# Another order of the work ahead of the batch loop, and an earlier place in the queue for five weight loads

## The chip, the cores and the metric

The kernel runs on one core of one Trainium2 chip. The metric is the device time of one execution in microseconds (us). Before the change the median of three runs is 1703.29 us (1701.52 to 1703.66).

## What is computed

The input is `x` of 16 batches x 256 tokens x 256 features, with a context of the same shape. Two residual blocks follow each other:

```python
x = x + xattn(layernorm(x), ctx)       # 16 heads of 64: q, k, v projections, softmax, Wo, bo
x = x + ffn(layernorm(x))              # ffn: h = x + self_attention(ln1(x)), 16 heads of 16,
                                       #      h + moe(ln2(h)): top 2 of 8 experts, 256 -> 1024 -> 256
```

All is float32. The experts have a capacity, so each token gets a rank within its expert, and tokens beyond the capacity are dropped.

## The kernel before

**Two parts.** The first part goes over the 16 batches in a loop that is software-pipelined by hand: body `i` works on batch `i` of the cross attention, on batch `i + 1` of its projections, and on batches `i - 1` to `i - 3` of the later stages. The second part goes over the experts. The change touches neither loop, only the straight code ahead of the first one, which the text calls the head. In the sources it is what is called with `i = -1`.

**What the head does.** It prepares batch 0. The tokens are normalized (`lnx_stats`, `lnx_apply`, and `rsqrt` on GpSimd between the two) and transposed on TensorE (`pe_T`: T0 for the tokens, T1 for the context). The projection weights Wq, Wk and Wv are loaded and split into a high and a low half (`split_hi`, `split_lo`), because each product of the projections is three matmuls of such halves (`three`, L357 to L359). Then follow ten projections in all: q0 to q3 and k0 to k3 (two heads' pairs each: 12 matmuls of 256 columns) and v00 and v10 (half of the heads for each half of the tokens: 6 matmuls of 512 columns). The loop's first body makes the other two, v01 and v11. X0 and X1 are the scores of the first two head pairs (`pe_X1`, 8 matmuls, L441); VectorE takes their row maxima (`x_max`, L1223), ScalarE their exponentials with the row sums (`x_exp`, L912), VectorE the reciprocals of the sums (`x_rec`, L1239), and GpSimd multiplies the probabilities by them (`norm_p`, L1699). The loop begins on TensorE with the transposes of the first pair's probabilities (`pe_XT(0, 0)`, L485).

**Banks.** All projections go through two PSUM banks, "dense 0" and "dense 1". Which bank a job uses is fixed by its place in the list `DENSE`: T0, q0, k0, q1, k1, q2, k3 and v00 use bank 0, T1, v10, k2 and q3 use bank 1. A job waits until the job before it on its bank has been copied out: `wait_dense`. The q and v jobs are copied out by ScalarE (`q` L879, `v` L888), the k jobs by VectorE (`k`, L1215). `HEAD` is the order of the jobs in the head; the wait values are counted from it.

**Engines and queues.** Each engine executes its instructions in the written order, and waits are written by hand on semaphores. All loads and stores of the head go through the queue of SyncE (SP), in order, with waits of SP's own between them. SP loads `x` and `ctx` of batch 0, the three projection weights, two bias vectors, `x` of batch 1, and then eleven small vectors and tables (`small`, counted by `ld_small`). Then SP waits for `pool_rest` (memsets on GpSimd) and `spare_ready` (one VectorE instruction at L1403 in the head), stores two slot tables and some zero rows, and then loads five weights on one semaphore `ld_self`: the output weights Wo and swo, and the self attention's swq, swk and swv. The next batches' loads follow.

**First body.** In the loop's first body TensorE has one extra job, `pe_biases` (L644, L647): the value biases times the output weights. It waits for all of `ld_self`. `xb_bias` on GpSimd needs its result later. `pe_T(0, 1)` needs the context of batch 1, which is loaded by SP behind the five weights.

Of the kernel before, what the change touches and what calls it, by code (L numbers as in the profile page):

```python
# [44 lines left out]
def xattn_moe(nc, x, ctx, Wq, bq, Wk, bk, Wv, bv, Wo, bo, swq, sbq, swk, sbk, swv, sbv, swo, sbo,  # L45
# [23 lines left out]
    with whole:  # L69
# [240 lines left out]
        HI_JOBS = ("T0", "T1", "P2q", "P2k")  # L310
        dbank = {job: n % 2 for n, (job, _) in enumerate(DENSE)}
        HEAD = ("T0", "T1", "q0", "k0", "q2", "q1", "v10", "k1", "k2", "q3", "v00", "k3")
        D_USE = [Uses(DENSE[k::2], [job for job in HEAD if dbank[job] == k]) for k in range(2)]
        D_HI = [Uses([u for u in DENSE[k::2] if u[0] in HI_JOBS]) for k in range(2)]
        ST_USE = Uses([("X0", 0), ("Y0", -2), ("X1", 0), ("Y1", -2), ("X2", 0), ("Y2", -2), ("X3", 0), ("Y3", -2),
# [87 lines left out]
        def pe_qk(pe, i, kind, n):  # L403
            b, job = i + 1, f"{kind}{n}"
            if not has(b):
                return
            wait_dense(pe, job, i)
            if n == 0:
                pe.wait_ge(*is_free("T0" if kind == "q" else "T1", i))
                if first(b):  # L410
                    pe.wait_ge(w_lo, 1 if kind == "q" else 2)
            pe_project(pe, job, *((Wqs, zT) if kind == "q" else (Wks, cT)), 2 * n)

        def pe_v(pe, i, n, half):
            b, job = i + 1 - half, f"v{n}{half}"
            if not has(b):
                return
            wait_dense(pe, job, i)
            if first(b):
                pe.wait_ge(w_lo, 3)  # L420
            for k in range(KD):
                last = three(pe, dense(job)[:, :], cT, Wvs, lambda m: m[:, k, n * P:(n + 1) * P],
                             lambda m: m[:, k, half * 512:(half + 1) * 512], k == 0, k == KD - 1)
            last.then_inc(dense_full[dbank[job]], 1)
# [297 lines left out]
        def _(pe):  # L722
# [2 lines left out]
            pe_T(pe, -1, 1)  # L725
            pe_qk(pe, -1, "q", 0)
            pe_qk(pe, -1, "k", 0)
            pe_qk(pe, -1, "q", 2)
            pe_X1(pe, -1, 0)
            pe_qk(pe, -1, "q", 1)  # L730
            pe_v(pe, -1, 1, 0)
            pe_X1(pe, -1, 1)
            pe_qk(pe, -1, "k", 1)
            pe_qk(pe, -1, "k", 2)
            pe_qk(pe, -1, "q", 3)
            pe_v(pe, -1, 0, 0)
            pe_qk(pe, -1, "k", 3)

            def body(i):
                pe_XT(pe, i, 0)  # L740
# [117 lines left out]
        def _(act):  # L858
# [123 lines left out]
            split_hi([1, 2])  # L982
            act.wait_ge(bq_scaled, 1)
            q(-1, 0)
            q(-1, 2)
            x_exp(-1, 0)
            q(-1, 1)
            v(-1, 1, 0)
            x_exp(-1, 1)
            act.wait_ge(ld_small, 16 * SMALL)  # L990
            q(-1, 3)
            v(-1, 0, 0)
# [131 lines left out]
        def _(dve):  # L1124
# [225 lines left out]
            def ranks(b, part):  # L1350
# [40 lines left out]
            split_lo([2])  # L1391
            k(-1, 0)
            x_max(-1, 0)
            x_rec(-1, 0)
            x_max(-1, 1)
            k(-1, 1)
            lnx_stats(1)
            x_rec(-1, 1)
            lnx_apply(1)
            k(-1, 2)  # L1400
            dve.wait_ge(ld_small, 16 * SMALL)
            dve.wait_ge(pool_rest, 1)
            dve.tensor_scalar(spare_ids, spare_ids, SPARE - 1, T, ALU.bitwise_and, ALU.bitwise_or)\  # L1403
               .then_inc(spare_ready, 1)
            k(-1, 3)

            def body(i):
                xt_out(i, 0)
# [200 lines left out]
        def _(pool):  # L1609
# [97 lines left out]
            def body(i):  # L1707
# [15 lines left out]
                rs("n2", i - 2)  # L1723
                base(i - 2)

            rsqrt("x", 1)
            norm_p(-1, 0)
            norm_p(-1, 1)
            iterations(pool, body)

# [66 lines left out]
        def _(sp):  # L1797
# [41 lines left out]
                small(dst[:, :], src.rearrange("(k p) -> p k", p=P))  # L1839
            small(wrs[:, :, :], wr.rearrange("(k p) e -> p k e", p=P))  # L1840
            assert count[0] == SMALL, count[0]
            sp.wait_ge(pool_rest, 1)
            sp.wait_ge(spare_ready, 1)
            for a, ids in enumerate((no_ids, spare_ids)):
                sp.dma_start(slot_d[a].rearrange("(p c) a -> p (c a)", p=P), ids).then_inc(zeroed[a], 16)
            sp.dma_start(out[T:T + SPARE, :].rearrange("(t p) d -> p t d", p=P), O2[:, :, :]).then_inc(spare_zeroed, 16)
            for dst, src in ((Wos[:, :, :], Wo.rearrange("h d n -> (h d) n")), (swos[:, :, :], swo),
                             *((m[:, :, :].bitcast(F32), w) for (m, _), w in zip(sw_parts, (swq, swk, swv)))):
                sp.dma_start(dst, by_row(src)).then_inc(ld_self, 16)

            def place_shifts(i, half):
                if not has(i - 1 - half):
# [150 lines left out]
```

## Time and profile before

| | |
|---|---|
| runs | median 1703.29 us, 1701.52 to 1703.66 |
| the profiled execution's own time | 1704.28 us |
| its span | 1702.5 us |
| TensorE (PE) | 12199 matmuls, 92% of the span busy |
| VectorE (DVE) | 60% busy |
| ScalarE (ACT) | 54% busy |
| GpSimd (POOL) | 56% busy |
| mean granted clock of TensorE | 0.957 |

The span runs from the first to the last instruction of the core; the time of the execution is 1.78 us longer. A granted clock of 1.00 is TensorE's upper level, 2.4 GHz, and 0.50 its lower, 1.2 GHz. The head takes the first 45.5 us of the span, up to the first transposes of the loop. In rows of the timeline matmuls are pipelined, so one begins before the one ahead of it ends: the distance between two starts is the pace.

### The profile page before, as it was taken

To read this page: it belongs to the slowest core of one execution; us is meant where nothing else is said; L and a number is where in the kernel's file an instruction comes from. 1 tells how busy PE (TensorE), PEld (TensorE's weight loads), DVE (VectorE), ACT (ScalarE), POOL (GpSimd) and SP (SyncE) were. 2 spreads that over 40 slices of the span, in tenths; PEclk is the share of its full clock that TensorE was granted. 3 is DMA by queue.
4 is the path that set the end of the run, shared out by engine and by line. 5 is a ranking of instruction groups with operands and counts; after the bars stand their busy time and mean duration, and the time that the engine had idled before them with its cause. 6 is when DMAs were issued, how large, how long until landed. Compare 5 with 4: busy or idle time off the path is not lost.

```text
span 1702.5 us, 37091 instructions
## 1 busy us (share of the span) xinstructions
PE 1565.5 (92%) x12199; PEld 1268.9 (75%) x12199; DVE 1019.0 (60%) x2380; ACT 922.0 (54%) x2425; POOL 950.8 (56%) x1018
## 2 busy tenths in 40 slices
PE   5999999999999999999999999988661999999996
PEld 4777777777777777777777777755431999999996
DVE  4455667667676676767667676666434555555542
ACT  3554656556565555656556565553221666666652
POOL 3464545565556555565565556554113678777764
PEclk9999999999999999999999999997655999999998
DMA  4202212123121222212123121222204344444332
GB/s 117 72 16 91 85 42 88 47 73 104 39 83 41 87 71 72 83 41 87 49 69 108 41 73 36 82 79 54 88 26 132 88 97 97 104 99 97 49 45 26
DMA packets 131874, 122.45 MB, mean 72 GB/s; under 512 B 32833, under 2 KB 122817, under 8 KB 131777
## 3 DMA queue, kind: packets, MB, share of 16 engines
q1 hardware_dynamic: 115392, 104.33, 20.3%
q0 software_dynamic: 16384, 16.86, 6.2%
q8 instruction: 57, 0.93, 0.2%
q14 instruction: 41, 0.33, 0.1%
HBM read 69.89 MB, written 42.60 MB: 66 GB/s over the span
## 4 chain that ended last, share of the span: by engine, by line
PE 79%; DVE 8%; issue 4%; ACT 3%; DMA 2%; POOL 1%; SPq 1%; DVEq 0%; ACTq 0%; POOLq 0%
PE dense L357 10%; PE dense L358 8%; PE dense L359 8%; PE dense L566 7%; PE scores L441 6%; PE attn_out L522 5%; PE scoresT L485 4%; PE attn_out L540 3%; PE scoresT L502 3%; DVE self_neg_max L1231 3%; PE attn_out L358 3%; PE attn_out L357 3%; PE attn_out L359 3%; PE scores L460 2%; ACT P_rows L912 2%
## 5 line engine op out<-in xcount | busy, mean ns | idle before, releaser
L1699 POOL TENSOR_SCALAR P_rows<-P_rows,rcx 128x256 f32<-128x256 f32 x512 | 467.4, 929 | 239.9 <-DVE rcx L1239 239.3
L912 ACT ACTIVATE P_rows<-scores,neg_max 128x256 f32<-128x256 f32 x512 | 235.4, 472 | 94.2 <-DVE neg_max L1223 94.2
L1223 DVE TENSOR_REDUCE neg_max<-scores 128x2 f32<-128x512 f32 x256 | 164.8, 686 | 106.7 <-PE scores L441 106.5
L1231 DVE TENSOR_REDUCE self_neg_max<-scores 128x2 f32<-128x512 f32 x256 | 164.1, 683 | 75.6 <-PE scores L460 75.3
L936 ACT ACTIVATE PT<-scoresT 128x512 f32<-128x512 f32 x256 | 138.9, 598 | 53.7 <-PE scoresT L502 52.4
L1570 DVE TENSOR_TENSOR Hl<-hid,Hh 128x512 fp32r<-128x512 f32 x128 | 85.9, 692 | 136.7 <-ACT Hh L1099 136.7
L921 ACT ACTIVATE PT<-scoresT 128x512 f32<-128x512 f32 x128 | 76.8, 600 | 158.6 <-PE scoresT L485 158.6
L1768 POOL DMA_INDIRECT out_rows<-ys,idx x64 | 114.2, 1785 | 48.7 <-DVE ys L1586 30.5
L441 PE MATMUL scores<-KT,QT 64*128 64x256 f32 x1024 | 137.1, 385 | 3.5 <-DVE self_neg_max L1231 1.4
L522 PE MATMUL attn_out<-PT,Vx 128*64 128x256 f32 x1024 | 139.6, 394 | 0.0
L485 PE MATMUL scoresT<-ident,P_rows 128*128 128x128 f32 x1024 | 137.6, 278 | 0.2
L485 PEld LDWEIGHTS scoresT<-ident,P_rows 128*128 128x128 f32 x1024 | 113.7, 141 | 17.5 <-issue 9.3
L566 PE MATMUL dense<-Wo,OT 128*128 128x256 f32 x512 | 123.8, 386 | 0.1
L1663 POOL DMA_INDIRECT slot_tokens<-tok_i,slot_u x64 | 64.8, 1012 | 88.2 <-DVE slot_u L1379 73.1
L566 PEld LDWEIGHTS dense<-Wo,OT 128*128 128x128 f32 x512 | 93.5, 190 | 16.1 <-ACT OT L927 0.5
L912 ACT ACTIVATION_READ_ACCUMULATOR P_rows<-scores,neg_max 128x1 f32 x512 | 103.9, 203 | 0.0
L441 PEld LDWEIGHTS scores<-KT,QT 64*128 64x128 f32 x1024 | 91.3, 188 | 15.7 <-issue 5.9
L1247 DVE COPY PT<-scoresT 128x512 f32<-128x512 f32 x128 | 87.7, 685 | 15.6 <-PE scoresT L485 11.8
L1751 POOL DMA_INDIRECT Xg<-n_rows,idx x64 | 75.2, 1175 | 38.7 <-POOL idx L1748 27.0
L540 PE MATMUL attn_out<-PT,Vs 128*32 128x256 f32 x1024 | 85.1, 416 | 9.4 <-ACT PT L936 9.4
L522 PEld LDWEIGHTS attn_out<-PT,Vx 128*64 128x64 f32 x1024 | 62.4, 136 | 40.3 <-issue 11.5
L357 PE MATMUL dense<-inputs_T,Wq_hi 128*128 128x256 f32 x256 | 80.1, 313 | 10.4 <-DVE inputs_T L1206 5.6
(266 smaller groups left out, 4492.2 us busy)
## 6 DMA issues: line engine op xcount, KB each, us to landing
self_q<-self_q_rows SPq DMA_DIRECT2D x128, 96.0 KB, 2.6
self_k<-self_k_rows SPq DMA_DIRECT2D x128, 96.0 KB, 2.5
self_q_rows<-q_parts_hi SPq DMA_DIRECT2D x64, 128.0 KB
self_k_rows<-k_parts_hi SPq DMA_DIRECT2D x64, 128.0 KB
w1s<-in_L_ffn_w SPq DMA_DIRECT2D x8, 1024.0 KB, 5.3
w2s<-in_L_ffn_w SPq DMA_DIRECT2D x8, 1024.0 KB, 7.9
xt<-in_x SPq DMA_DIRECT2D x16, 256.0 KB, 3.7
ct<-in_ctx SPq DMA_DIRECT2D x16, 256.0 KB, 2.7
```

The source lines that it names most:

```text
L357: pe.matmul(outp, a(lhs[0]), b(rhs[0]), start=start, stop=False)
L358: pe.matmul(outp, a(lhs[1]), b(rhs[0]), start=False, stop=False)
L359: return pe.matmul(outp, a(lhs[0]), b(rhs[1]), start=False, stop=stop)
L441: last = pe.matmul(bank(Sn[s])[:, q, :], QT[rows, t, at], KT[rows, t, :], start=True, stop=True)
L485: last = pe.transpose(Sp[s][:, k * S + q * P:k * S + (q + 1) * P], PN[:, p % 2, s, q, k * P:(k + 1) * P], ident[:, :])
L522: last = pe.matmul(Op[0][rows, 0:S], Vx[:, k, 2 * p + s, :], PT[:, s, k * S:(k + 1) * S], start=k == 0, stop=k == TT - 1)
L566: last = pe.matmul(bank(dense("XOm"))[:, q, :], OT[:, t, q * P:(q + 1) * P], Wos[:, t, :], start=t == 0, stop=t == HT - 1)
L912: last = act.activation(PN[:, r, s, q, :], bank(Sn[s])[:, q, :], ACT.Exp, bias=nm[:, q, h:h + 1], accum_out=den[:, r, 2 * s + q:2 * s + q ...
L936: act.activation(PT[:, 2 + 2 * (u % 2) + s, :], Sp[s][:, :], ACT.Exp, scale=YS).then_inc(scoresT_free[s], 1)
L1223: dve.tensor_reduce(nm[:, :, 2 * t + s], bank(Sn[s]), AX_X, ALU.max, negate=True)\
L1231: dve.tensor_reduce(nmy[:, :, HT * (t // 4) + 4 * s + t % 4], bank(Sn[s]), AX_X, ALU.max, negate=True).then_inc(scores_free[s], 1)
L1699: last = pool.tensor_scalar(PN[:, t % 2, s, q, :], PN[:, t % 2, s, q, :], rcx[:, t % 2, 2 * s + q:2 * s + q + 1], None, ALU.mult)
```

## The change

The order of the jobs in the head is rewritten on every engine. TensorE now takes k1 right behind X0, then k2, X1, k3, v10, q1, q2, q3, v00; before it was q2, X0, q1, v10, X1, k1, k2, q3, v00, k3. ScalarE's and VectorE's orders follow. On VectorE the statistics and the normalization of batch 1 (`lnx_stats(1)`, `lnx_apply(1)`) now stand behind the last copy of a k job. On GpSimd `norm_p(-1, 0)` stands ahead of `rsqrt("x", 1)`. On SP the five loads of `ld_self` now stand right behind the small vectors, ahead of the wait for `pool_rest` and `spare_ready` and of the stores behind that wait. No instruction is added or taken away.

```diff
--- before.py
+++ after.py
@@ -309,7 +309,7 @@
                  ("P2v", -1), ("P3aT", -2), ("XOm", 0), ("P3am", -2)]
         HI_JOBS = ("T0", "T1", "P2q", "P2k")
         dbank = {job: n % 2 for n, (job, _) in enumerate(DENSE)}
-        HEAD = ("T0", "T1", "q0", "k0", "q2", "q1", "v10", "k1", "k2", "q3", "v00", "k3")
+        HEAD = ("T0", "T1", "q0", "k0", "k1", "k2", "k3", "v10", "q1", "q2", "q3", "v00")
         D_USE = [Uses(DENSE[k::2], [job for job in HEAD if dbank[job] == k]) for k in range(2)]
         D_HI = [Uses([u for u in DENSE[k::2] if u[0] in HI_JOBS]) for k in range(2)]
         ST_USE = Uses([("X0", 0), ("Y0", -2), ("X1", 0), ("Y1", -2), ("X2", 0), ("Y2", -2), ("X3", 0), ("Y3", -2),
@@ -725,16 +725,16 @@
             pe_T(pe, -1, 1)
             pe_qk(pe, -1, "q", 0)
             pe_qk(pe, -1, "k", 0)
-            pe_qk(pe, -1, "q", 2)
             pe_X1(pe, -1, 0)
-            pe_qk(pe, -1, "q", 1)
-            pe_v(pe, -1, 1, 0)
-            pe_X1(pe, -1, 1)
             pe_qk(pe, -1, "k", 1)
             pe_qk(pe, -1, "k", 2)
+            pe_X1(pe, -1, 1)
+            pe_qk(pe, -1, "k", 3)
+            pe_v(pe, -1, 1, 0)
+            pe_qk(pe, -1, "q", 1)
+            pe_qk(pe, -1, "q", 2)
             pe_qk(pe, -1, "q", 3)
             pe_v(pe, -1, 0, 0)
-            pe_qk(pe, -1, "k", 3)
 
             def body(i):
                 pe_XT(pe, i, 0)
@@ -982,11 +982,11 @@
             split_hi([1, 2])
             act.wait_ge(bq_scaled, 1)
             q(-1, 0)
+            x_exp(-1, 0)
+            x_exp(-1, 1)
+            v(-1, 1, 0)
+            q(-1, 1)
             q(-1, 2)
-            x_exp(-1, 0)
-            q(-1, 1)
-            v(-1, 1, 0)
-            x_exp(-1, 1)
             act.wait_ge(ld_small, 16 * SMALL)
             q(-1, 3)
             v(-1, 0, 0)
@@ -1391,18 +1391,18 @@
             split_lo([2])
             k(-1, 0)
             x_max(-1, 0)
+            k(-1, 1)
             x_rec(-1, 0)
+            k(-1, 2)
             x_max(-1, 1)
-            k(-1, 1)
+            k(-1, 3)
+            x_rec(-1, 1)
             lnx_stats(1)
-            x_rec(-1, 1)
             lnx_apply(1)
-            k(-1, 2)
             dve.wait_ge(ld_small, 16 * SMALL)
             dve.wait_ge(pool_rest, 1)
             dve.tensor_scalar(spare_ids, spare_ids, SPARE - 1, T, ALU.bitwise_and, ALU.bitwise_or)\
                .then_inc(spare_ready, 1)
-            k(-1, 3)
 
             def body(i):
                 xt_out(i, 0)
@@ -1723,8 +1723,8 @@
                 rs("n2", i - 2)
                 base(i - 2)
 
+            norm_p(-1, 0)
             rsqrt("x", 1)
-            norm_p(-1, 0)
             norm_p(-1, 1)
             iterations(pool, body)
 
@@ -1839,14 +1839,14 @@
                 small(dst[:, :], src.rearrange("(k p) -> p k", p=P))
             small(wrs[:, :, :], wr.rearrange("(k p) e -> p k e", p=P))
             assert count[0] == SMALL, count[0]
+            for dst, src in ((Wos[:, :, :], Wo.rearrange("h d n -> (h d) n")), (swos[:, :, :], swo),
+                             *((m[:, :, :].bitcast(F32), w) for (m, _), w in zip(sw_parts, (swq, swk, swv)))):
+                sp.dma_start(dst, by_row(src)).then_inc(ld_self, 16)
             sp.wait_ge(pool_rest, 1)
             sp.wait_ge(spare_ready, 1)
             for a, ids in enumerate((no_ids, spare_ids)):
                 sp.dma_start(slot_d[a].rearrange("(p c) a -> p (c a)", p=P), ids).then_inc(zeroed[a], 16)
             sp.dma_start(out[T:T + SPARE, :].rearrange("(t p) d -> p t d", p=P), O2[:, :, :]).then_inc(spare_zeroed, 16)
-            for dst, src in ((Wos[:, :, :], Wo.rearrange("h d n -> (h d) n")), (swos[:, :, :], swo),
-                             *((m[:, :, :].bitcast(F32), w) for (m, _), w in zip(sw_parts, (swq, swk, swv)))):
-                sp.dma_start(dst, by_row(src)).then_inc(ld_self, 16)
 
             def place_shifts(i, half):
                 if not has(i - 1 - half):
```

## Rows read from the trace of the kernel before

**Rows 1.** The page: busy time by engine; the chain that ended last, by engine.
```profile
PE 1565.5 (92%) x12199; PEld 1268.9 (75%) x12199; DVE 1019.0 (60%) x2380; ACT 922.0 (54%) x2425; POOL 950.8 (56%) x1018
...
PE 79%; DVE 8%; issue 4%; ACT 3%; DMA 2%; POOL 1%; SPq 1%; DVEq 0%; ACTq 0%; POOLq 0%
```

**Rows 2.** The chain of waits, 30 to 50 us: start us, us, what.
```profile
32.86 0.88 DVE KT L1215 x2
...
33.73 0.67 DVE ln_st L1141 x2
...
35.15 0.73 POOL by_tile L1628
...
36.40 0.55 DVE tn L1152
...
36.95 0.79 DVE KT L1215 x2
```

**Rows 3.** Timeline of PE: start us, us, operation [idle before, what ended it].
```profile
22.52 0.58 PE L357 MATMUL dense<-inputs_T,Wq_hi 128*128 128x256 f32 x1 [0.97 <-DVE KT L1215]
...
25.38 1.74 PE L441 MATMUL scores<-KT,QT 64*128 64x256 f32 x8
...
27.05 0.38 PE L357 MATMUL dense<-inputs_T,Wq_hi 128*128 128x256 f32 x1
...
27.27 0.28 PE L358 MATMUL dense<-inputs_T,Wq_lo 128*128 128x256 f32 x1
...
28.58 0.40 PE L357 MATMUL dense<-Wv_hi,inputs_T 128*128 128x512 f32 x1
...
30.06 1.13 PE L441 MATMUL scores<-KT,QT 64*128 64x256 f32 x8
...
31.13 0.39 PE L357 MATMUL dense<-inputs_T,Wk_hi 128*128 128x256 f32 x1
...
37.78 0.58 PE L357 MATMUL dense<-inputs_T,Wq_hi 128*128 128x256 f32 x1 [3.52 <-DVE KT L1215]
...
40.51 0.63 PE L357 MATMUL dense<-Wv_hi,inputs_T 128*128 128x512 f32 x1
...
43.96 0.39 PE L357 MATMUL dense<-inputs_T,Wk_hi 128*128 128x256 f32 x1 [0.69 <-ACT Vx L888]
...
45.50 1.03 PE L485 MATMUL scoresT<-ident,P_rows 128*128 128x128 f32 x8
...
48.91 3.72 PE L644 MATMUL attn_out<-Wo,self_neg_max 128*128 128x256 f32 x16
...
57.19 0.60 PE L380 MATMUL dense<-ident,ct 128*128 128x128 f32 x4
```

**Rows 4.** Busy time by engine in four stretches, granted clock (PEclk), DMA share.
```profile
27.10:34.00 6.90, 6.90 (x52) 5.99 (x50) 3.90 (x9) 5.07 (x19) 0.00 (x0) 1.00 0.01 2
...
34.00:37.70 3.70, 0.26 (x3) 0.05 (x1) 2.50 (x10) 0.00 (x0) 2.78 (x4) 0.89 0.00 0
...
37.70:43.30 5.60, 5.49 (x18) 4.38 (x18) 0.13 (x2) 0.84 (x2) 5.43 (x7) 0.50 0.60 172
...
64.00:72.00 8.00, 7.20 (x55) 4.92 (x54) 4.29 (x8) 4.58 (x19) 5.39 (x7) 1.00 0.00 1
```

**Rows 5.** Timeline of ACT: the first exponential, and the copy behind the fourth.
```profile
27.88 0.47 ACT L912 ACTIVATE P_rows<-scores,neg_max 128x256 f32<-128x256 f32 x1 [1.55 <-DVE neg_max L1223]
...
29.69 0.85 ACT L879 ACTIVATE QT<-dense,bqc 128x256 f32<-128x256 f32 x2
```

**Rows 6.** Timeline of POOL: probabilities of the first two pairs, four instructions each.
```profile
35.86 7.26 POOL L1699 TENSOR_SCALAR P_rows<-P_rows,rcx 128x256 f32<-128x256 f32 x8
```

**Rows 7.** Timeline of SP: issue of the last small table, and of the last weight.
```profile
19.83 0.55 SPq L1799 DMA_DIRECT2D wrs<-in_L_ffn_wr  x1
...
41.92 0.67 SPq L1849 DMA_DIRECT2D k_parts_hi<-in_L_ffn_wv  x1
```

**Rows 8.** DMA issues up to 90 us: KB each, median us to landing.
```profile
k_parts_hi<-in_L_ffn_wv SPq DMA_DIRECT2D x1, 256.0 KB, 6.6
```


## The prediction

> **What bounds the kernel now.** I read the page first, for the engine that carries the time: TensorE is busy for 92% of the span and holds 79% of the chain that ended last [rows 1]. Work that delays TensorE at any place therefore delays the end, unless it waits there anyway. The edits are all in the head, so I next read TensorE's timeline up to the loop's first transposes at 45.50 [rows 3]. Three places show there. It waits 0.97 us ahead of 22.52, for the copy of k0. It waits 3.52 us ahead of 37.78, and 0.69 us ahead of 43.96. The chain of waits [rows 2] tells what the long one is: the copy of k1 ends at 33.73, then VectorE takes up the statistics of batch 1, waits for GpSimd's root, normalizes, and only then copies k2 (36.95, 0.79 us). q3 needs k2's bank, so TensorE stands still for work on the next batch that nothing needs yet. The last view is the table of stretches [rows 4]: the granted clock is 1.00 from 27.10 to 34, falls in the idle stretch after it (mean 0.89), and is 0.50, the lower level, from 37.70 to 43.30. So q3 and v00 run at half pace: q3 from 37.78 to 40.51 takes 2.73 us, where q1, the same 12 matmuls, takes 1.53 (27.05 to 28.58) [rows 3].
>
> **The order of the jobs on TensorE, ScalarE, VectorE and GpSimd.** I go through the new order with the durations of the old one; times are us of the span.
>
> Up to 22.52 nothing differs: q0, k0 and the copy of k0 stay. Before, q2 and X0 then took from 22.52 to 27.05 [rows 3]. Now X0 and k1 stand there, the same 20 matmuls in the other order, without a wait between them: bank 0 is free, for k0 has been copied. So k2 starts at 27.05. The pace of the old run changes just there: matmuls of 256 columns start 0.22 apart at 27.05 to 27.27, and q1 ends in its 1.53 us, where 12 took 2.86 from 22.52 to 25.38. I let the clock rise at the same point.
>
> From 27.05, each with its duration at the upper level: k2 1.53 (as q1), X1 1.07 (30.06 to 31.13), k3 1.53, v10 1.48 (28.58 to 30.06), q1 1.53. That is 34.19. Then q2 needs bank 0 from q1. A job's bank is free 2.61 us behind its first matmul: k1 started at 31.13 [rows 3], its copy began at 32.86 and took 0.88 [rows 2]. ScalarE's copy takes 0.85 [rows 5], the same. q1 started at 32.66, so q2 starts at 32.66 + 2.61 + 0.05 = 35.32, after a new stall of 1.13. Then q2 1.54 (as k3 before, 43.96 to 45.50, also behind a wait), q3 1.53, v00 1.48: the loop's transposes begin at 39.87. Before it was 45.50. The gain is 5.63.
>
> The same by parts: the two waits go, 3.52 and 0.69, the new one costs 1.13; by the clock q3 saves 1.20, and v00, which from 40.51 to 43.96 less the wait took 2.76, saves 1.28. 3.52 + 0.69 - 1.13 + 1.20 + 1.28 = 5.56, against 5.63; the rest lies in where a matmul is said to end.
>
> **What could be late instead.** X1 needs the exponentials of X0: they ended at 29.69 [rows 5], 4.31 behind X0's start at 25.38 [rows 3]; now 22.52 + 4.31 and some 0.16 for a first matmul behind a wait gives 27.0, and X1 comes at 28.58. k3 needs bank 0 from k1: k1 ends at about 27.2, its copy 0.9 later, and k3 comes at 29.65. v10 needs bank 1 from k2: 27.05 + 2.61 = 29.66, and it comes at 31.18. q1 needs bank 0 from k3: 29.65 + 2.61 = 32.26 against 32.66, the closest, with 0.4 to spare. On ScalarE, q1's copy stands behind X1's exponentials (28.58 + 4.31 = 32.9 at most) and one copy of v10 (under 0.85): 33.8, and q1's matmuls end at 34.3. v00 needs q2's bank: 37.93 against 38.39.
>
> The loop's first transposes need the first pair's probabilities. GpSimd's eight instructions for two pairs took 7.26 [rows 6], 3.63 a pair. It starts when the reciprocal is there, about 28.1, and ends at 31.7, eight us ahead of 39.87. Its `rsqrt` of batch 1, now behind it, waits for VectorE's statistics, which come behind the reciprocal of X1 at about 33.1; from the statistics to the end of the normalization VectorE and GpSimd took 3.2 (33.73 to 36.95) [rows 2], so 36.3. The tokens of batch 1 are transposed just ahead of 57.19 [rows 3], now 51.6. All these edits cost nothing; without the cover (batch 1 normalized only after 51.6) TensorE would wait for it there.
>
> **The five loads.** Before, the last was issued at 41.92 [rows 7] and landed 6.6 later [rows 8], at 48.5; the job that waits for all five, the biases, started at 48.91 [rows 3]: 0.4 to spare. With the biases now at 43.3 and the loads unmoved, `spare_ready` would come at about 36.3, and the last landing 11.6 behind it, as before (48.5 less 36.95): 47.9, so TensorE would wait 4.6 there. Moved, they follow the small table issued from 19.83 to 20.38; five issues of 0.67 and 6.6 to land end at 30.3, 13 us early. What is moved past them: the wait for `spare_ready`, the slot tables, the zero rows and the context of batch 1, all issued behind 36.3 when these loads are done. That context is issued right behind the last weight before, at 42.6; now it stands some 1.6 behind `spare_ready` (the same stores without five issues of 0.67: 42.6 - 36.95 - 3.35 = 2.3 at most), at 38.6, and is read at 51.6. The transfers now run beside k0 to v10, on a DMA share that was 0.01 from 27.10 to 34, while before they ran beside k3 to X2, which kept their pace [rows 3]. Cost nothing; a bound on the bad side is a landing behind 43.3, which needs the issue to be held up for 13 us.
>
> **The sum.** The profiled execution took 1704.28, its span 1702.5. Behind 45.50 everything hangs on what I have gone through, so it moves as a whole: 1704.28 - 5.63 = 1698.65. Its time is 0.99 above the median of the runs, so against the median it is 1697.66.
>
> The moment when the clock rises is the uncertain term. The trace shows two rises. The first came 4.53 us after the wait that ended at 22.52. The second came later: work began again at 37.78, and the clock was still at 0.50 until 43.30 [rows 4], 5.5 us. With 5.5 to 6.2 (43.96, where the fast pace is back) the rise falls at 28.0 to 28.7, k2 runs slow, and 0.5 to 0.8 are lost: a gain of 4.8 to 5.1. On the other side, a rise as soon as X0 is through (24.4) would speed up all of k1: 1.2 more, 6.8. I take 5.4, near the first rise, as it follows the very same work: **1697.9 us** against the median.
>
> The Trainium skill says in "TensorE: Matmul & The Clock Gate", part 1, "The HAM clock gate", that the number of slow matmuls ahead of the rise varies from run to run of one kernel, with 6, 11 and 14 in its example. The two rises in this trace, after 4.53 and after 5.5 us, agree. By the row of the first rise the sum is 1697.66, by the second some 1698.4.
>
> **Rivals.**
>
> *The clock falls again in the new stall.* TensorE stands still for 1.13 us ahead of q2. If the clock falls there, q2, q3 and v00 run at the lower level: 1.2 + 1.2 + 1.3 = 3.7 lost, a gain of 1.9, 1701.4. For it: the stall of 3.52 did take the clock down. Against it: in the loop TensorE idles 0.80 of the 8 us from 64 to 72 and the clock stays at 1.00 [rows 4], and the new stall is nearer to these than to 3.52.
>
> *The old runs did not all lose the clock.* If in the median run of before the clock did not fall at 37, the 1.20 + 1.28 of the clock were never paid, and the gain is 5.6 - 2.5 = 3.1: 1700.2. For it: the moment of a fall need not be the same in each run, and the runs spread over 2.1 us. Against it: the stall is there in every run, and the median is only 0.99 under the profiled time.
>
> *The loads do not come early.* If SP holds them up, the biases wait, up to 4.6: a gain of 1.0, 1702.3. Only an issue later than 36 does this.
>
> *Slower: the clock does not rise in the head.* The order puts X0, with its operands of 64 rows, right behind the wait at 22.52, and if TensorE's clock stayed at the lower level through the head, k2 to v00 would take up to 22.0 in place of 12.8 (five jobs of 12 matmuls 2.73 each, X1 1.67 from 25.38 to 27.05, v10 and v00 2.76 each, the stall kept): the loop begins at 49.0, 3.5 later than before, 1706.8, and each job of the first body that stays slow adds to it. It loses 9.2 in 22 us, so it eats the whole gain if the rise comes later than about 40.5. Against it: X0 stood at 25.38 in the stretch that brought the first rise, and all of that stretch is kept.
>
> **Chances.** Forecast 0.66, the fall in the new stall 0.12, before without the fall 0.11, late loads or another wait in the first body 0.06, slower 0.05. About 0.2%, or 3.4 us, is what a measurement of this kernel can tell from no change: faster means under 1699.9. The forecast's own range is 1696.5 to 1699.5 (gains of 6.8 to 3.8). Nearly all of it is faster, and a part of the second rival, which lies near the border: 0.69. Within 0.2%: the rest of the rivals that keep a gain, and of the last one a rise that comes in time to keep it near zero: 0.28. Slower: 0.03. The range for 8 in 10 reaches to both rivals of the clock: 1696.2 to 1701.4.
>
> **What would show it.** In the profile after: no wait over 1.3 us on TensorE between 22.5 and the loop's transposes, one of about 1.1 ahead of q2; the transposes at about 39.9; a granted clock of 1.00 from 28 on; the biases at 43.3 with no wait ahead; all five weights landed by 31; everything behind moved by the same amount. It is wrong if the transposes stand at 42 or later, if the clock is 0.50 anywhere from 29 to 40, or if TensorE waits for the loads, or if the head is shorter by 5 us and the time is not.

## The result, and the profile after

The first four executions of the changed kernel have a median of 1692.71 us (1690.17 to 1697.73), those of the kernel before 1702.87: a ratio of 0.9941, with a 95% interval of 0.9923 to 0.9958. The forecast was 1697.9, in a range of 1696.2 to 1701.4. So the direction was right, and the time lay 3.5 us below the range. The profiled execution took 1697.73 with a span of 1696.0, against 1704.28 and 1702.5 before; it is the slowest of the four.

The timeline of TensorE after, with the columns of [rows 3]:

```profile
22.73 2.08 PE L441 MATMUL scores<-KT,QT 64*128 64x256 f32 x8 [1.06 <-DVE KT L1215]
...
24.74 0.58 PE L357 MATMUL dense<-inputs_T,Wk_hi 128*128 128x256 f32 x1
...
27.46 0.32 PE L357 MATMUL dense<-inputs_T,Wk_hi 128*128 128x256 f32 x1
...
29.03 1.13 PE L441 MATMUL scores<-KT,QT 64*128 64x256 f32 x8
...
30.09 0.39 PE L357 MATMUL dense<-inputs_T,Wk_hi 128*128 128x256 f32 x1
...
31.63 0.40 PE L357 MATMUL dense<-Wv_hi,inputs_T 128*128 128x512 f32 x1
...
33.02 0.28 PE L357 MATMUL dense<-inputs_T,Wq_hi 128*128 128x256 f32 x1
...
35.54 0.39 PE L357 MATMUL dense<-inputs_T,Wq_hi 128*128 128x256 f32 x1 [0.93 <-ACT QT L879]
...
37.08 0.28 PE L357 MATMUL dense<-inputs_T,Wq_hi 128*128 128x256 f32 x1
...
38.52 0.40 PE L357 MATMUL dense<-Wv_hi,inputs_T 128*128 128x512 f32 x1
...
39.91 1.03 PE L485 MATMUL scoresT<-ident,P_rows 128*128 128x128 f32 x8
...
43.34 3.72 PE L644 MATMUL attn_out<-Wo,self_neg_max 128*128 128x256 f32 x16
```

The forecast had, in the same order: X0 22.52, k2 27.05, X1 28.58, k3 29.65, v10 31.18, q1 32.66, q2 35.32 behind a stall of 1.13, q3 36.86, v00 38.39, the loop's transposes 39.87, the biases 43.3. No start is off by more than 0.45 us, and the wait of 3.52 us of [rows 3] is gone. What the row of q2 shows is the one wait that took its place, 0.93 us for ScalarE's copy of q1. The stretches, with the columns of [rows 4]:

```profile
27.00:34.00 7.00, 7.00 (x51) 6.23 (x50) 5.01 (x14) 3.01 (x12) 3.65 (x4) 1.00 0.25 86
...
34.00:40.00 6.00, 5.07 (x37) 4.56 (x36) 1.19 (x4) 2.52 (x6) 4.63 (x6) 1.00 0.32 86
```

No row answers to [rows 2], since the chain of waits no longer goes through batch 1's normalization. In the chain after, from 20 to 50 us, the copy below stands between q1 and q2. The probabilities of [rows 6] now begin ahead of that normalization; their row stands below the copy:

```profile
34.65 0.85 ACT QT L879 x2
```

```profile
28.84 3.65 POOL L1699 TENSOR_SCALAR P_rows<-P_rows,rcx 128x256 f32<-128x256 f32 x4 [14.86 <-DVE rcx L1239]
```

The granted clock is 1.00 through the head's second half, where [rows 4] had 0.50 from 37.70 on.

One reading of the prediction needs care: the first rise of the clock is seen in the pace alone. In the trace of before the granted clock stands at 1.00 ahead of 27.05 too, though 12 matmuls take 2.86 us there (from 22.52), about as long as the 2.73 at a granted 0.50 (from 37.78). The 0.22 from 27.05 to 27.27 does not show the quicker pace yet; the 0.12 from 27.27 to 27.39 does. The stretch and the matmul, from the trace of before:

```profile
22.50:27.00 4.50, 4.48 (x20) 3.80 (x20) 0.00 (x0) 0.84 (x2) 0.00 (x0) 1.00 0.00 0
```

```profile
27.39 0.28 PE L359 MATMUL dense<-inputs_T,Wq_hi 128*128 128x256 f32 x1
```

So below, "upper pace" and "the rise" ahead of the first fall of the granted clock are read from the starts of matmuls.

SP's queue, where [rows 7] had the last weight at 41.92, and the landing of that weight, as in [rows 8]:

```profile
23.10 0.85 SPq L1844 DMA_DIRECT2D k_parts_hi<-in_L_ffn_wv  x1
...
37.77 0.47 SPq L1815 DMA_DIRECT2D ct<-in_ctx  x1
```

```profile
k_parts_hi<-in_L_ffn_wv SPq DMA_DIRECT2D x1, 256.0 KB, 6.5
```

The weights are in by 29.6, the biases start 13.7 us later without a wait, and the context of batch 1, issued at 37.77, is read at 51.6.

The page's first line, with [rows 1]: TensorE's work is the same, and its share too.

```profile
PE 1563.0 (92%) x12199; PEld 1266.8 (75%) x12199; DVE 1018.8 (60%) x2380; ACT 923.5 (54%) x2425; POOL 945.7 (56%) x1018
```

So the profiled execution did what was forecast, and the medians did more. Two questions were left: is there a second gain, outside the head, and is each part of the sum right by itself?

### The profile page after: what moved, and what is told of

The parts are those of the page before. It is cut to its first block, busy times and chain, and to the rows that moved or that the text cites. A ratio compares the mean times of both kernels' runs of the same rounds, so it can differ in the third digit from the quotient of the medians.

```text
span 1696.0 us, 37091 instructions
## 1 busy us (share of the span) xinstructions
PE 1563.0 (92%) x12199; PEld 1266.8 (75%) x12199; DVE 1018.8 (60%) x2380; ACT 923.5 (54%) x2425; POOL 945.7 (56%) x1018
## 4 chain that ended last, share of the span: by engine, by line
PE 79%; DVE 8%; issue 4%; ACT 3%; DMA 2%; POOL 1%; SPq 1%; DVEq 0%; ACTq 0%; POOLq 0%
PE dense L357 10%; PE dense L358 8%; PE dense L359 8%; PE dense L566 7%; PE scores L441 6%; PE attn_out L522 5%; PE scoresT L485 4%; PE attn_out L540 3%; PE scoresT L502 3%; PE attn_out L358 3%; PE attn_out L359 3%; PE attn_out L357 3%; DVE self_neg_max L1231 3%; PE scores L460 2%; PE scores L358 2%
## 5 line engine op out<-in xcount | busy, mean ns | idle before, releaser
L566 PE MATMUL dense<-Wo,OT 128*128 128x256 f32 x512 | 123.8, 386 | 0.1
L566 PEld LDWEIGHTS dense<-Wo,OT 128*128 128x128 f32 x512 | 93.5, 190 | 16.1 <-ACT OT L927 0.5
L1626 POOL TENSOR_SCALAR by_tile<-mv_z_n 128x2 f32<-128x2 f32 x32 | 7.3, 227 | 145.7 <-DVE mv_z_n L1145 145.7
```

The source lines that it names most:

```text
L566: last = pe.matmul(bank(dense("XOm"))[:, q, :], OT[:, t, q * P:(q + 1) * P], Wos[:, t, :], start=t == 0, stop=t == HT - 1)
```

## Experiment: is the first median the typical one?

The changed kernel was run three more times, in sets of executions beside the kernel before on the same chip, and each kernel was profiled twice more by itself. No edit. The sets:

> The changed kernel once more, to see whether the profiled execution, 6.6 us faster than the one of before, or the median of the other executions, 10 us faster, is the typical one. Theory 'head': the time moves by what TensorE gains up to the loop's first transposes, 5.6 us, and all beyond it is scatter that arises in the stretch from 1120 to 1320 us, where the loop runs out and the clock is at its lower level half of the time: median 1693 to 1698, the first transposes at 39.9 +-0.5, and a gain at 1100 us of 4.5 to 5.6 in this trace too. Rival 'loop': the batch loop itself runs faster in most executions: the gain at 1100 us would be 8 to 10. Rival 'luck': the four executions were lucky, the median is 1697 to 1698.

> The changed kernel a third time. The first four executions had a median 10.2 us under before, the next nine 6.9 us with a ratio of 0.9966. Theory 'head': the gain is the head's 5.6 us, give or take the moment at which the clock rises, and single executions scatter by some 3 us either way for both kernels, so four of them can lie low: ratio 0.9955 to 0.9975 again. Rival 'a faster state of the loop': now and then, as in the first four, a whole set lies at 0.994.

> The changed kernel, a fourth set of executions. If the gain is the head's 5.8 us and the rest scatter: ratio 0.9955 to 0.9975, the four sets together 0.996 to 0.9966. If there is a second gain: 0.9945 or less.

| set | changed: median (range, runs) | before: median (runs) | ratio, 95% interval |
|---|---|---|---|
| first | 1692.71 (1690.17 to 1697.73, 4) | 1702.87 (4) | 0.9941, 0.9923 to 0.9958 |
| second | 1695.87 (1694.98 to 1700.81, 9) | 1702.73 (32) | 0.9966, 0.9954 to 0.9979 |
| third | 1693.74 (1692.37 to 1698.38, 6) | 1701.95 (23) | 0.9958, 0.9944 to 0.9972 |
| fourth | 1695.50 (1692.81 to 1697.19, 6) | 1702.20 (23) | 0.9958, 0.9944 to 0.9972 |

All executions together: the 25 of the changed kernel have a mean of 1695.4 and a median of 1695.66, the 82 of before a mean of 1701.95 and a median of 1702.35. The difference of the means is 6.6 us (5.5 to 7.6, from drawing both sets anew 8000 times). The first median was the lowest of four; the three later sets, without the one that raised the question, have means 6.1 us apart (5.0 to 7.2). One execution alone says little: those of before lie between 1696.5 and 1707.0, those of the changed kernel between 1690.2 and 1700.8.

The single traces:

> A second trace of the kernel before, for the spread of its parts. Theory 'lottery of the clock and of the first load': q0 begins between 12.3 and 15.1, the biases 31.4 to 34.5 us behind q0 depending on when the clock rises (22 to 27.5) and on how long it stays down behind the wait ahead of q3 (0, 3.4 or 6.8 us), and from the biases to the end 1652 to 1654. Rival: the spread sits behind the biases, in the loop or where it runs out, 3 us or more between two traces of one kernel.

> A fourth trace of the changed kernel. Theory 'lottery': the biases 27.9 to 28.5 us behind q0 as in the three traces so far (25.7 if the clock rises by 20), no fall between 28 and 40, and 1652 to 1654 from the biases to the end, as in the kernel before. Rival 'a faster state': 1648 or less behind the biases.

> As for the trace before it of this kernel: biases 31.4 to 34.5 us behind q0, 1652 to 1654 from there to the end.

> As for the trace before it of this kernel: biases 25.7 to 28.5 us behind q0, 1652 to 1654 from there to the end.

From the second trace of before, and the second single one of the changed kernel, the first matmul of q0, the waits behind it, and the biases:

```profile
14.63 0.55 PE L357 MATMUL dense<-inputs_T,Wq_hi 128*128 128x256 f32 x1 [5.71 <-DVE inputs_T L1206]
...
37.34 0.58 PE L357 MATMUL dense<-inputs_T,Wq_hi 128*128 128x256 f32 x1 [3.52 <-DVE KT L1215]
...
43.52 0.38 PE L357 MATMUL dense<-inputs_T,Wk_hi 128*128 128x256 f32 x1 [0.69 <-ACT Vx L888]
...
48.48 3.72 PE L644 MATMUL attn_out<-Wo,self_neg_max 128*128 128x256 f32 x16
```

```profile
14.94 0.55 PE L357 MATMUL dense<-inputs_T,Wq_hi 128*128 128x256 f32 x1 [5.86 <-DVE inputs_T L1206]
...
22.83 2.08 PE L441 MATMUL scores<-KT,QT 64*128 64x256 f32 x8 [1.06 <-DVE KT L1215]
...
35.62 0.39 PE L357 MATMUL dense<-inputs_T,Wq_hi 128*128 128x256 f32 x1 [0.93 <-ACT QT L879]
...
43.41 3.72 PE L644 MATMUL attn_out<-Wo,self_neg_max 128*128 128x256 f32 x16
```

Over all traces of the two kernels, from such rows and the spans:

| kernel | traces | q0 starts | q0 to the biases | biases to the end of the span |
|---|---|---|---|---|
| before | 3 | 14.20 to 14.73 | 34.18, 33.85, 34.24: mean 34.09 | 1650.6 to 1653.6 |
| changed | 6 | 13.78 to 14.94 | 28.49, 27.97, 28.11, 27.89, 28.47, 28.56: mean 28.25 | 1652.4 to 1654.4 |

The head is 5.84 us shorter, without overlap between the two kernels, and behind it the changed kernel gains nothing (the means are 1652.4 and 1653.2). The rival of a second gain there, 1648 or less behind the biases, is in no trace. The rival of a faster loop, 8 to 10 us ahead by its end, is in none either: the loop's last output projection (L566) starts at 1177.2 to 1178.5 before and at 1170.8 to 1175.4 after, with means some 5 us apart. Two expectations were missed. The second trace of before has 1650.6 behind the biases, where 1652 to 1654 was expected, so traces of one kernel differ there by up to 3 us. The first repeat has the transposes at 38.34 in place of 39.4 or later, as its q0 starts 1 us early.

The traces have a limit: all six of the changed kernel are of executions above the median of the 25 (1695.87 to 1699.32, against 1695.66). What an execution of 1690 us does otherwise has not been seen.

## Experiments: the parts one by one

**The loads alone.** The order of before, the loads moved:

```diff
+            for dst, src in ((Wos[:, :, :], Wo.rearrange("h d n -> (h d) n")), (swos[:, :, :], swo),
...
             sp.wait_ge(pool_rest, 1)
             sp.wait_ge(spare_ready, 1)
...
-            for dst, src in ((Wos[:, :, :], Wo.rearrange("h d n -> (h d) n")), (swos[:, :, :], swo),
```

> The order of before, with only the five weight loads moved ahead of the wait. Theory 'head': TensorE's timeline up to the biases stays as it was (first transposes at 45.5, biases at 48.9, no wait of theirs goes, since the loads had landed 0.4 us before): ratio 1.000, within +-0.15%. Rival 'early loads': the 4 to 5 us beyond the head's gain come from the loads being out of the way of the first body's other transfers: 1698 to 1699, ratio 0.997.

Measured: 1701.75 against 1702.73, ratio 1.000 (0.9987 to 1.0012). Early loads alone bring nothing that can be told from noise. Its trace was lucky in another way: the pace is already the upper one behind 22.36, and behind the wait ahead of q3, again 3.53 us, the clock was down for a shorter time:

```profile
36.00:39.00 3.00, 3.00 (x14) 2.90 (x15) 0.00 (x0) 0.18 (x1) 3.00 (x4) 0.50 0.53 130
...
39.00:44.00 5.00, 4.31 (x29) 3.67 (x28) 1.26 (x3) 1.86 (x4) 2.16 (x3) 1.00 0.28 93
```

So the biases stood at 45.96, 31.40 behind q0, where the traces of before have 34.1. That is the scatter of the clock, seen within one order of work on TensorE. The Trainium skill's sentence on it ("TensorE: Matmul & The Clock Gate", part 1), that the number of slow matmuls varies from run to run, is borne out: the same order has the upper pace from 22.36 in this trace and from 27.05 in [rows 3].

**The order alone.** The changed kernel, the loads put back behind the wait:

```diff
-            for dst, src in ((Wos[:, :, :], Wo.rearrange("h d n -> (h d) n")), (swos[:, :, :], swo),
...
             sp.wait_ge(pool_rest, 1)
             sp.wait_ge(spare_ready, 1)
...
+            for dst, src in ((Wos[:, :, :], Wo.rearrange("h d n -> (h d) n")), (swos[:, :, :], swo),
```

> The new order, with the five loads left behind the wait. Theory 'head': first transposes at 39.9, but the biases wait on TensorE for the loads from 43.3 to about 47.9, and 1.0 us of the gain is left: 1701.5 to 1702.5, ratio 0.9994. If the loads land earlier than worked out (spare_ready at 35 in place of 36.3), the wait is 3 us and the gain 2.5. Rival 'order': what is beyond the head's gain comes with the order, whatever the loads do: about 1697, ratio 0.9965.

Measured: 1702.28 against 1702.73, ratio 0.9995 (0.9984 to 1.0007). That is 0.9 us where 1.0 was forecast, and it can't be told from nothing. In its timeline TensorE waits for the last of the loads, as worked out (39.44 issued, 6.8 to land):

```profile
46.32 5.38 PE L644 MATMUL attn_out<-Wo,self_neg_max 128*128 128x256 f32 x16 [3.84 <-DMA k_parts_hi<-in_L_ffn_wv]
```

The wait also took the clock down again (0.57 from 47 to 51). Neither part alone brings a gain that can be told from noise; together they bring 6.6 us. The loads had 0.4 us to spare before, so nearly all that the order gains turns into a wait for them unless they move too.

**One step of the order alone.** The order of before with the loads moved, and on VectorE the copy of k2 ahead of batch 1's statistics:

```diff
             k(-1, 1)
+            k(-1, 2)
             lnx_stats(1)
             x_rec(-1, 1)
             lnx_apply(1)
-            k(-1, 2)
```

> The order of before on TensorE, ScalarE and GpSimd, with the loads moved, and on VectorE one step alone: k2 is copied out ahead of the statistics of batch 1. Theory 'head': the wait of 3.5 us ahead of q3 shrinks to 1.1 (k2's bank is free 2.61 us behind its first matmul), the clock stays at its upper level, q3 and v00 take 1.5 each, the wait ahead of k3 stays at 0.7 to 1.1, and the first transposes stand at 40.6: a gain of 4.9 in the head, nearly all that the change brings, and a median 4.9 under before. Rival: the clock falls all the same, then q3 and v00 stay at 2.7 each and the gain is 2.4.

Measured: 1698.79 against 1702.73, ratio 0.9979 (0.9967 to 0.999). That is 3.6 us (1.7 to 5.6), where 4.9 was forecast. The trace:

```profile
35.79 0.39 PE L357 MATMUL dense<-inputs_T,Wq_hi 128*128 128x256 f32 x1 [0.97 <-DVE KT L1215]
...
39.55 0.39 PE L357 MATMUL dense<-inputs_T,Wk_hi 128*128 128x256 f32 x1 [0.69 <-ACT Vx L888]
...
41.61 1.09 PE L485 MATMUL scoresT<-ident,P_rows 128*128 128x128 f32 x8 [0.37 <-POOL P_rows L1699]
```

The wait ahead of q3 is 0.97 in place of 3.52, and the pace behind it is the upper one. The transposes come 1 us later than forecast: a part is q0's late start at 15.10, and 0.37 a wait for GpSimd, whose work on the first pair's probabilities I had not followed in this variant (there, `rsqrt` of batch 1 still stands ahead of it). From q0 to the biases it is 30.00, 4.1 less than before. One line on VectorE, with the loads moved, thus brings most of the gain. The changed kernel, which has GpSimd's two steps the other way round, does not show the 0.37; that edit was not tried alone.

**The clock's share.** The order of before with the loads moved, and idle transposes in the wait ahead of q3:

```diff
             pe_qk(pe, -1, "k", 2)
+            for _ in range(28):
+                pe.transpose(Sp[0][:, 0:P], ident[:, :], ident[:, :])
             pe_qk(pe, -1, "q", 3)
```

> The order of before with the loads moved, and 28 idle transposes (3.1 us) in the wait ahead of q3, which leave out nothing and add nothing to the result. The wait itself stays, but TensorE's clock does not fall in it. Theory: q3 and v00 take 1.5 each in place of 2.7, the loop's first transposes come at 42.6 to 43, and the median is 2.5 under before; this is the clock's share of the gain. Rival: timed executions mostly do not lose the clock in that wait, then the ratio is 1.000.

Measured: 1699.52 against 1702.20, ratio 0.9981 (0.997 to 0.9991). That is 3.2 us with an interval of 1.5 to 5.1; 2.5 was forecast. The trace shows the wait still there, filled, and q3 at full pace behind it:

```profile
34.06 3.22 PE L736 MATMUL scoresT<-ident 128*128 128x128 f32 x28
...
37.74 0.39 PE L357 MATMUL dense<-inputs_T,Wq_hi 128*128 128x256 f32 x1 [0.46 <-DVE KT L1217]
...
43.05 1.03 PE L485 MATMUL scoresT<-ident,P_rows 128*128 128x128 f32 x8
```

This is the term of the forecast that the second rival put in doubt: it held that most executions do not lose the clock there. A gain so clear of zero says that they do. The biases stand 31.85 behind q0 here, 2.2 less than before.

## Experiments: warming up, padding, and a better order

**Idle transposes ahead of q0**, in the changed kernel and in the kernel before:

```diff
             pe.wait_ge(pool_consts, 1)
+            def warm(n):
+                for _ in range(n):
+                    pe.transpose(Sp[0][:, 0:P], ident[:, :], ident[:, :])
+            warm(18)
             pe_T(pe, -1, 0)
             pe_T(pe, -1, 1)
+            warm(36)
```

> The changed kernel, with 54 idle transposes of the identity into a bank that the head does not use, 18 ahead of T0 and 36 behind T1, where TensorE waits in any case; they leave out nothing and add nothing to the result. Theory 'the clock's rise is what scatters in the head': TensorE is at its upper level from q0 on, q0, k0 and k1 take 1.55 each in place of 2.6 to 2.9 and X0 1.07, so the first transposes of the loop stand at 36 to 36.5 and no longer vary with the moment of the rise: 3.5 us under the changed kernel. Rival: the clock falls again in the wait of about 2 us ahead of q0; then nothing is gained, first transposes at 39.9.

> The kernel before, with the same 54 idle transposes. Theory: q0, k0, q2, X0 at the upper level, the first transposes at 42.0 if the wait ahead of q3 still takes the clock down, at 39.7 if not; a gain of 3.5 or 5.8 over before. The difference to the changed kernel with the same transposes is then what the change is worth without the first rise: 5.7 if the clock falls in the wait, 3.4 (the stalls alone) if not.

Measured: 0.9979 (0.9968 to 0.9989) for the changed kernel so warmed, against 0.9958 without it in the same set; 1.0004 (0.9993 to 1.0014) for the kernel before. Forecast were gains of 3.5 us or more for both, so both forecasts missed. The changed kernel is 2.8 us slower by the medians than its six unwarmed executions of that set (1696.56 against 1693.74), but only 0.9 slower than the median of all 25, so even a loss is not clear. In the traces the outcome differs. The first is of the changed kernel (the fastest of its 12 executions), where 0.50 us of idle time is left ahead of q0 and the pace is the upper one; it stays so over a wait of 2.03 ahead of k0. The second is of the kernel before, where the transposes were through earlier, TensorE idled 2.60 us, and the clock fell:

```profile
8.52 4.99 PE L726 MATMUL scoresT<-ident 128*128 128x128 f32 x36
...
14.01 0.36 PE L357 MATMUL dense<-inputs_T,Wq_hi 128*128 128x256 f32 x1 [0.50 <-DVE inputs_T L1211]
...
17.71 0.38 PE L357 MATMUL dense<-inputs_T,Wk_hi 128*128 128x256 f32 x1 [2.03 <-ACT QT L884]
```

```profile
7.69 4.09 PE L726 MATMUL scoresT<-ident 128*128 128x128 f32 x36
...
14.39 0.35 PE L357 MATMUL dense<-inputs_T,Wq_hi 128*128 128x256 f32 x1 [2.60 <-DVE inputs_T L1211]
```

```profile
15.00:21.00 6.00, 4.88 (x22) 4.30 (x20) 4.45 (x3) 2.21 (x3) 0.00 (x0) 0.50 0.69 89
```

From q0 to the biases it took 24.86 us in the first, 3.4 less than the changed kernel, and 31.52 in the second, 2.6 less than before. So the head did get shorter in both. Part of that is lost again elsewhere: among the experts both traces have a wait of 1.7 us that the kernels without added transposes don't have, of which more below. How often the timed executions lost the clock ahead of q0 can't be seen; the experiment is inconclusive on the rise.

**Padding.** The changed kernel with the head's gain put back as work:

```diff
             pe_v(pe, -1, 0, 0)
+            for _ in range(52):
+                pe.transpose(Sp[0][:, 0:P], ident[:, :], ident[:, :])
```

> The changed kernel with 52 idle transposes (5.7 us at the upper level) between v00 and the loop; they leave out nothing and add nothing to the result. Theory 'head': it gives back the head's gain and nothing else differs, ratio 1.000 within 0.1%, first transposes at 45.3 to 45.6. Rival 'a second gain': the changed kernel has 1 to 4 us more, from the loads or the loop, and they stay: ratio 0.9975 to 0.9994.

Measured: 1704.61 against 1702.20, ratio 1.0018 (1.0008 to 1.0027). Neither theory had it slower than before. The head is nearly as meant: the padding starts at 39.43 and the transposes at 45.10. But among the experts, at 1499, TensorE stood still once, in the waits of TensorE from 1400 to 1600 us:

```profile
PE scoresT L690 <- issue: 2.1, 1, 2.1
```

The trace of the changed kernel has no wait there at all. If every execution has this stall, which one trace can't show, the median without it would be 1702.5, the same as before. Read so, no second gain is left when the head's gain is taken back, and the 2 us are the price of the probe itself.

**A further order**, in which jobs of one bank have something else between them (only the lines of `HEAD` and those added on TensorE are shown; ScalarE's and VectorE's orders follow):

```diff
-        HEAD = ("T0", "T1", "q0", "k0", "k1", "k2", "k3", "v10", "q1", "q2", "q3", "v00")
+        HEAD = ("T0", "T1", "q0", "k2", "k0", "v10", "k1", "k3", "q3", "q1", "q2", "v00")
...
+            pe.wait_ge(w_lo, 2)
+            pe_qk(pe, -1, "k", 2)
             pe_qk(pe, -1, "k", 0)
+            pe_v(pe, -1, 1, 0)
+            pe_qk(pe, -1, "k", 1)
             pe_X1(pe, -1, 0)
+            pe_qk(pe, -1, "k", 3)
+            pe_qk(pe, -1, "q", 3)
+            pe_qk(pe, -1, "q", 1)
             pe_X1(pe, -1, 1)
             pe_qk(pe, -1, "q", 2)
             pe_v(pe, -1, 0, 0)
```

> The changed kernel with a further order, in which jobs of bank 0 have a job of bank 1 or the scores between them where one is to be had: q0, k2, k0, v10, k1, X0, k3, q3, q1, X1, q2, v00. Theory 'stalls and the clock they hold down': the waits of 1.0 ahead of k0 and of 1.1 ahead of X0 go, TensorE works without a break from 14.8 on, so the clock rises by 21 in place of 25 to 27.5, and only the wait ahead of v00 is left: first transposes at 35.5 to 37, 3 to 4.4 us under the changed kernel. Rival: the scores of the first pairs, now 3 us later, make the loop's first transposes wait for GpSimd: first transposes at 38 or later, a gain under 2.

Measured: 1693.77, ratio 0.996 (0.9946 to 0.9975), the same as the changed kernel's 0.9958 in that set, where 3 to 4.4 us more were forecast. Its trace has 25.67 from q0 to the biases, 2.6 less than the changed kernel; why the timed executions don't show that is open (both medians are of six). The waits ahead of k0 and X0 went, but the one ahead of v00 was 1.84 and took the clock down, so that the transposes behind it took twice their time:

```profile
31.43 0.50 PE L357 MATMUL dense<-Wv_hi,inputs_T 128*128 128x512 f32 x1 [1.84 <-ACT QT L880]
...
33.36 1.91 PE L485 MATMUL scoresT<-ident,P_rows 128*128 128x128 f32 x8
```

```profile
33.00:35.50 2.50, 2.50 (x12) 2.20 (x10) 1.32 (x4) 1.20 (x2) 2.50 (x3) 0.50 0.06 13
```

The next version keeps this order and moves v00 behind the loop's first transposes; shown against the version above:

```diff
-            pe_v(pe, -1, 0, 0)

             def body(i):
                 pe_XT(pe, i, 0)
+                if first(i):
+                    pe_v(pe, -1, 0, 0)
```

> The further order of jobs, with v00 taken behind the loop's first transposes, which need not wait for it, so that the wait of 1.8 us ahead of v00 goes and the clock does not fall there. Theory 'head': the biases 22.5 to 23.5 us behind q0, in place of 28.3 in the changed kernel and 25.7 in the further order without this, and a time 4.5 to 6 under the changed kernel, ratio to before 0.993. Rival: the gain is not kept, as the timed executions of the further order showed hardly more than the changed kernel: ratio 0.9955 to 0.996.

Measured: 1690.93 (1688.97 to 1693.79), ratio 0.9935 (0.992 to 0.9949); the changed kernel had 1695.50 in the same set. It beats both kernels, and by what its trace says: from q0 to the biases 23.58, 4.7 less than the changed kernel; the medians differ by 4.6 (again of six executions each).

```profile
14.90 0.55 PE L357 MATMUL dense<-inputs_T,Wq_hi 128*128 128x256 f32 x1 [6.03 <-DVE inputs_T L1208]
...
19.46 0.28 PE L359 MATMUL dense<-inputs_T,Wk_hi 128*128 128x256 f32 x1
19.57 0.28 PE L357 MATMUL dense<-inputs_T,Wk_hi 128*128 128x256 f32 x1
...
32.46 1.04 PE L485 MATMUL scoresT<-ident,P_rows 128*128 128x128 f32 x8
...
34.46 0.50 PE L357 MATMUL dense<-Wv_hi,inputs_T 128*128 128x512 f32 x1 [0.97 <-ACT QT L881]
...
38.48 3.72 PE L644 MATMUL attn_out<-Wo,self_neg_max 128*128 128x256 f32 x16
```

Only one wait of 0.97 is left, and it did not touch the clock. A part of the gain in this trace is an earlier rise: the matmuls have the upper pace from 19.46, 4.6 behind q0, where the nine traces of the two kernels have it from 11 to 13 behind q0.

## Why the prediction was wrong, step by step

- *What bounds the kernel, and the stall.* Right. The copy of k2 behind batch 1's statistics cost the wait and the clock; the one-line variant, with the loads moved, shows it (0.9979).
- *The order of the jobs.* Right to 0.45 us at each start. From q0 to the biases, three traces against six, the gain is 5.84, where the sum had 5.63.
- *The five loads.* Right: moved alone they give a ratio of 1.000; left behind, they take the order's gain down to a ratio of 0.9995, by a wait of 3.84 in place of the 4.6 that was worked out.
- *The clock.* The share of 1.20 + 1.28 is right (2.5 forecast, 3.2 measured, 1.5 to 5.1). The lower gain that I took for the rise, "I take 5.4, near the first rise", was a step the wrong way: it allowed for a later rise in the new order alone, while both orders have the upper pace from 11 to 13 us behind q0. The count of 4.53 us from the wait at 22.52 is not borne out either: with the loads moved alone the upper pace is there right behind that wait. And two rises in one trace say nothing of one run against another; it takes the traces of several runs, as above.
- *The sum and the range: here it failed.* "The forecast's own range is 1696.5 to 1699.5 (gains of 6.8 to 3.8)", and the wider one to 1696.2, were built from the unknown costs of the head, and had no term for how far executions of one kernel lie apart. The prediction names the 2.1 us between three runs of before, and 3.4 us as what a measurement can tell from no change, but the range uses neither. 82 runs of before span 10.5 us and 25 of the changed kernel 10.6. Of the 5.2 us between the forecast and the first median, three parts can be told. The first median, of four executions, lies 3.0 below that of all 25: that part is the luck of a small draw, which the range should have allowed for. The base was 0.9 too high: the median of three runs was 1703.29, that of 82 is 1702.35. And the gain was put too low by the other 1.3: the medians of all executions lie 6.7 apart, where I had 5.4. By the means it is 6.6 (5.5 to 7.6), of which the head's traces show 5.8; without the first set it is 6.1 (5.0 to 7.2), so how far 5.4 was too low is not settled.
- *What stays open.* All timed executions together gain 6.6, the traces 5.0 from end to end (5.84 in the head, less 0.8 behind it). The gap is within what so few traces can tell. A second gain has no place in any trace, but no trace is of an execution of the changed kernel below its median; the padded kernel leaves none, but with its own disturbance of 2 us that is weak evidence. Where the 10 us of scatter come from is open in part: in 78 timed executions of before, 0.001 more of mean granted clock goes with 1.0 us less (correlation -0.68), in the 25 of the changed kernel only with 0.4 (-0.22).

## What to carry to other kernels

Work for a later stage that stands ahead of a copy in an engine's queue holds up the whole chain behind that copy's buffer; its price is the wait and then the slow clock behind the wait. When an order gets faster, look for the transfer that was just in time: here the loads had 0.4 us to spare, and neither edit showed a gain without the other. Before a forecast of 0.3%, learn how far single executions lie apart, from more than three, and give the range a term for the few that will be measured.

## What the runs showed that was not expected

- Instructions added far ahead can cost time much later. The three kernels with 52 or 54 idle transposes show one stall of 1.7 to 2.1 us with no visible releaser in the experts' loop (one trace each), over a thousand us behind them; the kernel with 28 and those with none don't have it. From the trace of the warmed changed kernel, the same wait as shown for the padded one:

```profile
PE scoresT L690 <- issue: 1.7, 1, 1.7
```

  What TensorE waits for there isn't shown; a probe made of extra instructions should be checked for it. The Trainium skill, in "Advanced Engine Details and Errata", "ISA Cache", describes an instruction cache of 32 KB (128 KB on TensorE) with lines of 16 KB, 256 instructions each. A loop that comes to lie otherwise across such lines would fit a stall that depends on how many instructions stand ahead of it, but no run here shows that this is the cause.
- Waits of 0.93, 0.97 and 2.03 us in the head left TensorE at its upper level; behind 1.84, 2.60 and 3.52 us it was at 0.50. So the length of a wait alone does not tell. In one trace of the changed kernel it also fell once early in the loop, behind a stretch in which TensorE was busy for 2.34 of 4 us:

```profile
128.00:132.00 4.00, 2.34 (x17) 1.24 (x15) 1.59 (x4) 2.69 (x10) 3.40 (x4) 1.00 0.74 223
...
132.50:135.50 3.00, 3.00 (x16) 3.00 (x15) 1.68 (x4) 0.10 (x1) 2.69 (x3) 0.50 0.90 291
```
